# Where two convolutions stand in a scan, and where VectorE turns them: one reordering in the delta mixer

## The chip, the cores and the metric

The kernel runs on one core of a Trainium2 chip. A core has TensorE for matmuls (PE in the profile, its weight loads PEld), VectorE (DVE), ScalarE (ACT), GpSimd (POOL) and SyncE (SP), each with a queue of its own that is worked off in order, and semaphores on which an engine waits for another. The metric is the device time of one execution in microseconds (us).

## The reference

Eight layers follow each other on 32 sequences of 256 tokens with 128 channels, each with a layer norm in front and its result added back. The change touches one of them, the seventh, a delta rule mixer with 4 heads of 32 channels. What it computes, shortened:

```
q, k, v = silu(causal_conv4(x @ Wq)), silu(causal_conv4(x @ Wk)), silu(causal_conv4(x @ Wv))
beta    = sigmoid(x @ Wb)
local   = causal_conv(v, 7 taps)       # per channel
mid     = causal_conv(v, 25 taps)      # per channel
# delta rule on chunks of 32 tokens, q and k normalised, kb = k * beta
T = inverse of (1 + strictly lower part of kb k^T);  u = T (v * beta);  w = T kb
for each chunk i, in order:
    u_i = u_i - w_i S
    o_i = q_i S + mask(q_i k_i^T) u_i
    S   = S + k_i^T u_i
outs = [local, mid, delta, v]
p    = softmax(router(x, means, variances and products of outs))
y    = normalised(sum_i p_i * outs_i) @ Wo
```

## The kernel before

The mixer works on 16 units of two sequences (512 tokens) each. A unit's data lie as 128 partitions (4 heads of 32 channels) by 512 tokens, or turned in blocks of 32 as 16 blocks of 32 tokens. The loop is a software pipeline: one pass, `half_of(k, s)`, is written out for each engine by hand. In half k the engines compute the inverse and the scan of unit k, project and convolve unit k + 1, and route, mix and write back units k - 1 and k - 2. Halves 0 and 1 are unrolled, then a hardware loop of 7 rounds holds two halves each; so six joints between halves lie at the loop's jump back. A call that ends in a counter (`until(eng, counter, n)`) waits for a semaphore's count.

**TensorE** in half k: `turn_x(k + 1)` (L1863) turns the normalised input; `gram(k)` makes the products of k with the keys, 128 small matmuls as the profile counts them, and waits for `normed`; `project(0..2, k + 1)` makes v, q and k of the next unit, each four shifted matmuls 512 columns wide. `project(0, n)` overwrites the bank `Y[1]` and waits for `conv_sb` of unit n - 1. Between them lie four levels of the inverse, `level_q` and `level_d`, each waiting for VectorE; then the router's `hidden_x`, `hidden_f` and `logits`; then `apply_inverse(k)`. Behind that comes the scan over 8 chunks (two sequences at once): step c has `scan_u` (from step 1; waits until ScalarE has copied S out of step c - 1), `scan_past`, `scan_s` (to step 6; waits until ScalarE has copied u) and `scan_o`. The last `scan_o` signals `o_ps`. Nearly all of these matmuls are recorded on one line, L1856, and are told apart by their tiles.

Into the scan are woven the convolutions of unit k + 1 over shifted copies of v (`vS`, which lies in the tile `prod`): the 25 taps of the middle one as 7 groups (tile `G_midd`), summed up in `Y[1]`, and the 7 taps of the local one as 2 groups (tile `G_locd`) in `Y[2]`; a group is one matmul a head, 512 columns wide, two in the profile's count. `convolve_local` signals `conv_ps`.

**ScalarE** copies u and S in each scan step, then `take_o` (the scan's output, L2155) and `square_mixed` (L2133, L2134).

**VectorE** in half k: `take_gram(k)` (L2251 to L2258, it gives V and its transpose), then the levels' masks and sums with the features of unit k - 1 in between, `turn_qk`, `square_sums`, `shift_logits`, `normalize_x(k + 2)`, `weights` and `mix` of unit k - 1, `normalise(k + 1)` (L2223 to L2229; its end signals `normed`), `mean_squares(k - 1)` (L2329 to L2331, waits for ScalarE's squares), `weigh_v(k + 1)` (L2237 to L2240), and `turn_convs(k + 1)` (L2245, L2246), which waits for `conv_ps`, turns both convolutions out of `Y[1]` and `Y[2]`, and signals `conv_sb`.

**SyncE** issues the 16 DMAs that write the shifted copies of v; **GpSimd** takes two reciprocal roots a half and keeps a copy of x.

Of the kernel before, what the change touches and what calls it, by code (L numbers as in the profile page):

```python
# [1690 lines left out]
def delta_rule_mixer(sh, w):  # L1691
# [22 lines left out]
    with Stage(nc, "delta") as st:  # L1714
# [46 lines left out]
        def until(eng, counter, n, m=None):  # L1761

            count = counter.now(n, m)
            if not isinstance(count, int) or count > 0:
                eng.wait_ge(counter.sem, count)

        def started(n):
            return not isinstance(n, int) or n >= 0
# [13 lines left out]
        def own(h):  # L1782
            return slice(HS * h, HS * h + HS)
# [4 lines left out]
        def two(ap):  # L1788
            return ap.rearrange("p (s t) -> p s t", s=2)
# [7 lines left out]
        def spread(ap):  # L1797
            return ap.unsqueeze(len(ap.shape)).broadcast_to([*ap.shape, HS])

        with nc.Block() as block:  # L1800
# [51 lines left out]
            def _(pe):  # L1852
                ident = sh.c("ident")

                def mm(out, lhsT, rhs, start=True, stop=True):
                    return pe.matmul(out, lhsT, rhs, start=start, stop=stop, skip_group_check=True)  # L1856

                def turn_x(n):
                    until(pe, xhat_ready, n)
                    until(pe, lgT_sb, n - 3)  # L1860
                    until(pe, beta_sb, n - 1)
                    for k in range(4):
                        ins = pe.transpose(Y[0][:, col(k)], xhat[:, k, :], ident)  # L1863
                    ins.then_inc(xT_ps.sem, 1)
# [18 lines left out]
                def convolve_mid(n, groups):  # L1883

                    if 0 in groups:
                        until(pe, shifted, n)
                        until(pe, v_sb, n)
                        until(pe, h1_sb, n - 2)
                    for m in groups:
                        for b in range(NH):  # L1890
                            mm(two(Y[1][own(b), :]), w["G_midd"][:, 224 * b + 32 * m:224 * b + 32 * m + 32], vS[:, b, :, 4 * m:4 * m + T], start=(m == 0), stop=(m == 6))

                def convolve_local(n):
                    until(pe, q_sb, n)
                    for m in range(2):
                        for b in range(NH):
                            at = MID - LOCAL + 4 * m
                            ins = mm(two(Y[2][own(b), :]), w["G_locd"][:, 64 * b + 32 * m:64 * b + 32 * m + 32], vS[:, b, :, at:at + T], start=(m == 0), stop=(m == 1))
                    ins.then_inc(conv_ps.sem, 1)
# [103 lines left out]
                def project_out(n):  # L2003
                    until(pe, oT_ready, n)
                    for k in range(4):
                        ins = mm(Y[3][:, col(k)], oT[:, col(k)], w["G_wo"])
                    ins.then_inc(out_ps.sem, 1)

                def half_of(k, s):
                    route = started(k - 1)  # L2010
                    turn_x(k + 1)
                    gram(k, s)
                    project(0, k + 1, (0, 1, 2, 3))
                    level_q(k, 0)
                    project(1, k + 1, (0, 1))
                    level_d(k, 0)
                    if started(k - 2):
                        project_out(k - 2)
                    project(1, k + 1, (2, 3))
                    level_q(k, 1)  # L2020
                    project(2, k + 1, (0, 1))
                    level_d(k, 1)
                    project(2, k + 1, (2, 3))
                    level_q(k, 2)
                    project_beta(k + 1)
                    level_d(k, 2)
                    if route:
                        hidden_x(k - 1, 1 - s, k + 1)
                    level_q(k, 3)
                    if route:  # L2030
                        hidden_f(k - 1)
                    level_d(k, 3)
                    if route:
                        logits(k - 1, k + 1)
                    apply_inverse(k, s)
                    for c in range(8):
                        if c:
                            scan_u(k, s, c)
                            scan_past(k, s, c)
                        if c < 7:  # L2040
                            scan_s(k, s, c)
                        scan_o(k, s, c)
                        if c < 7:
                            convolve_mid(k + 1, (c,))
                    convolve_local(k + 1)

                for n in range(3):
                    for tau in range(TAPS):
# [149 lines left out]
            def _(vec):  # L2198
                c = Chain(vec, ch)
# [20 lines left out]
                def normalise(n, s):  # L2220

                    until(vec, rn_ready, n)
                    vec.tensor_tensor(q_t[:], q_t[:], spread(rn[:, 0]), ALU.mult)  # L2223
                    c.link(vec.tensor_tensor(k_t[s][:], k_t[s][:], spread(rn[:, 1]), ALU.mult))
                    vec.transpose(nkq[s][:, 1, :], q_t[:].rearrange("p b d -> p (b d)"))
                    c.link(vec.transpose(kT[s][:], k_t[s][:].rearrange("p b d -> p (b d)")))
                    until(vec, beta_sb, n)
                    c.link(vec.scalar_tensor_tensor(nkq[s][:, 0, :], kT[s][:], -1.0, betaB[:], ALU.mult, ALU.mult))
                    vec.transpose(nkb_t[s][:], nkq[s][:, 0, :]).then_inc(normed.sem, 1)  # L2229
# [13 lines left out]
                def turn_convs(n, s):  # L2243
                    until(vec, conv_ps, n)
                    vec.transpose(outs[s][:, 1, :], Y[1][:])  # L2245
                    vec.transpose(outs[s][:, 0, :], Y[2][:]).then_inc(conv_sb.sem, 1)  # L2246
# [71 lines left out]
                def mix(n, s):  # L2318
                    until(vec, squared, n)
                    l4 = lg[:, :, 0:4].rearrange("p b j -> p j b")  # L2320
                    c.link(vec.tensor_tensor(four(sqo[:]), four(outs[s][:]), l4.unsqueeze(3).broadcast_to([P, 4, BL, HS]), ALU.mult))
                    c.link(vec.tensor_tensor(sqo[:, 0:2, :], sqo[:, 0:2, :], sqo[:, 2:4, :], ALU.add))
                    vec.tensor_tensor(mixed[:].rearrange("p b d -> p (b d)"), sqo[:, 0, :], sqo[:, 1, :], ALU.add).then_inc(mixed_ready.sem, 1)
                    until(vec, mixed_ready, n)
                    vec.tensor_tensor(mw[:], mixed[:], per_block(w["G_mixt"], BL), ALU.mult).then_inc(mw_ready.sem, 1)
# [23 lines left out]
                def half_of(k, s):  # L2349
                    route, t = started(k - 1), 1 - s  # L2350
                    c.restart()
                    take_gram(k)
                    if started(k - 2):
                        scale_out(k - 2)
                    if route:
                        sums(k - 1, t)
                    mask_q(k, 0)
                    if route:
                        products(k - 1, t, 0)
                    grow_v(k, 0)  # L2360
                    if started(k - 2):
                        add_back(k - 2)
                    if route:
                        products(k - 1, t, 1)
                        made = c.mark(products(k - 1, t, 2))
                    mask_q(k, 1)
                    if route:
                        square_features(k - 1)
                    grow_v(k, 1)
                    if route:  # L2370
                        c.need(made)
                        product_features(k - 1, 0)
                    mask_q(k, 2)
                    if route:
                        made = c.mark(product_features(k - 1, 1))
                    grow_v(k, 2)
                    if route:
                        c.need(made)
                        finish_features(k - 1)
                    mask_q(k, 3)  # L2380
                    turn_qk(k + 1, t)
                    grow_v(k, 3)
                    square_sums(k + 1)
                    if route:
                        shift_logits(k - 1)
                    normalize_x(k + 2)
                    if route:
                        weights(k - 1)
                        mix(k - 1, t)
                    normalise(k + 1, t)  # L2390
                    if route:
                        mean_squares(k - 1)
                    weigh_v(k + 1, t)
                    turn_convs(k + 1, t)

                vec.wait_ge(prep.sem, 1)
                for n, name in enumerate(("G_wq", "G_wk", "G_wv")):
# [203 lines left out]
```

## Time and profile before

| what | value |
|---|---|
| median of 3 runs | 6250.1 us (6248.93 to 6250.95) |
| the profiled execution | 6259.31 us, span of its instructions 6257.3 us |
| TensorE busy over the span | 5451.6 us (87%) |
| VectorE busy | 3489.5 us (56%) |
| ScalarE busy | 1862.2 us (30%) |
| GpSimd busy | 601.0 us (10%) |
| the mixer, from its first matmuls to the next layer's | about 4438 to 5692 us of the span |
| one half, loop middle to its end (`turn_x` to `turn_x`) | 5125.80 to 5195.52 us |

Busy shares are means over eight layers with different limits, so the mixer is read from its own stretch. A step of the pipeline is long because engines wait for each other; which wait ends last at a joint tells what a change there is worth. "Idle before" in a row is the time for which the engine stood still ahead of it, and the name behind the arrow is what ended that; "issue" there means that no semaphore explains it.

### The profile page before, as it was taken

To read this page: it belongs to the slowest core of one execution; us is meant where nothing else is said; L and a number is where in the kernel's file an instruction comes from. 1 tells how busy PE (TensorE), PEld (TensorE's weight loads), DVE (VectorE), ACT (ScalarE), POOL (GpSimd) and SP (SyncE) were. 2 spreads that over 40 slices of the span, in tenths; PEclk is the share of its full clock that TensorE was granted. 3 is DMA by queue.
4 is the path that set the end of the run, shared out by engine and by line. 5 is a ranking of instruction groups with operands and counts; after the bars stand their busy time and mean duration, and the time that the engine had idled before them with its cause. 6 is when DMAs were issued, how large, how long until landed. Compare 5 with 4: busy or idle time off the path is not lost. (4 is left out here: it accounts for less than half of the span.)

```text
span 6257.3 us, 157742 instructions
## 1 busy us (share of the span) xinstructions
PE 5451.6 (87%) x63646; PEld 3821.3 (61%) x63710; DVE 3489.5 (56%) x6633; ACT 1862.2 (30%) x3397; POOL 601.0 (10%) x620
## 2 busy tenths in 40 slices
PE   5888879989999799999999999799777887785998
PEld 2444545448888544568888887677544444444776
DVE  4555566665555666655555555444456666665443
ACT  2333323331111233334444443222222222221222
POOL 3556500000000000000000000000011111110000
PEclk9999889998999799999999999899899999995999
DMA  3000000000000000000000000000000001000000
GB/s 96 0 0 0 0 0 0 0 0 0 0 0 0 0 0 0 0 0 0 0 0 0 0 0 0 0 0 0 16 18 18 18 20 24 19 18 0 0 0 27
DMA packets 38243, 43.48 MB, mean 7 GB/s; under 512 B 6736, under 2 KB 34608, under 8 KB 37552
## 3 DMA queue, kind: packets, MB, share of 16 engines
q1 hardware_dynamic: 32080, 27.90, 1.8%
q10 hardware_dynamic: 5856, 10.77, 0.5%
q8 instruction: 280, 4.59, 0.3%
q14 instruction: 27, 0.22, 0.0%
HBM read 14.96 MB, written 4.19 MB: 3 GB/s over the span
## 5 line engine op out<-in xcount | busy, mean ns | idle before, releaser
L1387 DVE SCALAR_TENSOR_TENSOR large_f<-large_qk_ps,large_e 128x512 f32<-128x512 f32 x257 | 177.8, 692 | 437.5 <-ACT large_e L1347 437.5
L1234 PE MATMUL large_o_ps<-large_v,large_A 128*128 128x65 f32 x3072 | 395.6, 278 | 4.1
L1234 PEld LDWEIGHTS large_o_ps<-large_v,large_A 128*128 128x128 f32 x3072 | 362.1, 191 | 38.3 <-issue 10.8
L490 ACT ACTIVATE latent_probs<-latent_ring 128x1024 f32<-128x1024 f32 x192 | 186.2, 1021 | 299.1 <-PE latent_ring L383 299.1
L1157 DVE TENSOR_TENSOR small_A<-small_scores,consts 128x1024 f32<-128x1024 f32 x128 | 155.0, 1223 | 202.9 <-PE small_scores L1023 202.9
L1023 PE MATMUL small_o_ps<-small_A,small_v_pad 128*128 128x128 f32 x2048 | 263.7, 284 | 0.0
L1023 PEld LDWEIGHTS small_o_ps<-small_A,small_v_pad 128*128 128x128 f32 x2048 | 253.5, 200 | 5.5
L584 DVE TENSOR_REDUCE latent_part<-latent_ring 128x8 f32<-128x1024 f32 x132 | 155.0, 1216 | 177.6 <-PE latent_ring L359 177.6
L1398 DVE TENSOR_TENSOR large_A<-large_scores,large_mask 128x768 f32<-128x768 f32 x256 | 242.9, 949 | 7.3 <-PE large_scores L1234 7.3
L1234 PE MATMUL large_scores<-large_f 64*128 64x256 f32 (+1 forms) x2048 | 238.2, 349 | 0.0
L1234 PEld LDWEIGHTS large_scores<-large_f 64*128 64x128 f32 x2048 | 181.3, 186 | 86.1 <-issue 74.3
L1856 PE MATMUL delta_wide_bank<-delta_xT,delta_wtap 128*128 128x512 f32 x408 | 214.0, 658 | 20.3 <-DVE delta_outs L2246 18.8
L1023 PE MATMUL small_scores<-small_q_h,small_f 32*128 32x128 f32 x2048 | 219.4, 304 | 0.6 <-DVE small_q_h L1143 0.6
L1345 ACT ACTIVATE large_neg<-large_qk_ps 128x512 f32<-128x512 f32 x257 | 153.4, 597 | 217.6 <-PE large_qk_ps L1234 217.6
L1023 PEld LDWEIGHTS small_scores<-small_q_h,small_f 32*128 32x128 f32 x2048 | 199.7, 204 | 13.9 <-issue 6.1
L1356 ACT COPY large_yT<-large_yT_ps 128x256 f32<-128x256 f32 x256 | 95.3, 372 | 357.1 <-PE large_yT_ps L1295 357.1
L402 PEld LDWEIGHTS latent_out_ps<-latent_probs,latent_v_pad 128*32 128x32 f32 x3072 | 101.3, 112 | 136.4 <-POOL latent_probs L539 111.6
L402 PE MATMUL latent_out_ps<-latent_probs,latent_v_pad 128*32 128x128 f32 x3072 | 128.5, 283 | 57.9 <-POOL latent_probs L539 57.9
L1564 PE MATMUL ffn_h_h_ps<-ffn_h_xin,F_w 128*128 128x128 f32 x1024 | 153.5, 296 | 27.4 <-DVE ffn_h_selp L1647 26.6
L1564 PE MATMUL ffn_f_h_ps<-ffn_f_xin,F_w 128*128 128x128 f32 x1024 | 150.6, 292 | 27.4 <-DVE ffn_f_selp L1647 26.6
L1841 POOL MEMSET delta_half<- 128x32 f32 x1 | 0.1, 124 | 1716.5 <-POOLq L80 1716.5
L1347 ACT ACTIVATE large_e<-large_neg 128x512 f32<-128x512 f32 x257 | 161.8, 630 | 8.1
(485 smaller groups left out, 12393.7 us busy)
## 6 DMA issues: line engine op xcount, KB each, us to landing
delta_prod<-delta_v_f SPq DMA_DIRECT2D x272, 70.0 KB
F_w<-F_w_dram ACTq DMA_DIRECT2D x2, 2048.0 KB, 20.0
out_dram<-x SPq DMA_DIRECT2D x1, 4096.0 KB, 15.9
consts<-const_dram ACTq DMA_DIRECT2D x1, 514.5 KB, 3.6
B_w1T<-B_w1T_dram ACTq DMA_DIRECT2D x1, 512.0 KB, 8.4
B_w3T<-B_w3T_dram ACTq DMA_DIRECT2D x1, 512.0 KB, 9.8
B_w2T<-B_w2T_dram ACTq DMA_DIRECT2D x1, 512.0 KB, 11.7
E_wqT<-E_wqT_dram ACTq DMA_DIRECT2D x1, 512.0 KB, 13.5
```

The source lines that it names most:

```text
L402: ins = pe.matmul(O[32 * (g % 4):32 * (g % 4) + 32, at:at + 128], v_pad[s][:, tk, GROUPS * SLOT * t + SLOT * g:GROUPS * SLOT * t + SLOT * ...
L490: act.activation(probs[u][:, 8 * p:8 * p + 8, :], pair(T_SLOT[u][p]), ACT.Exp, scale=SCALE).then_inc(expd.sem, 1)
L584: ins = vec.tensor_reduce(out, pair(S_SLOT[u][p]).rearrange("p (j r) t -> p j r t", r=4), AX.X, ALU.max)
L1023: return pe.matmul(out, lhsT, rhs, start=start, stop=stop, **k)
L1157: vec.tensor_tensor(A[:, u % 2, :].rearrange("p (b t) -> p b t", b=8), S[:, 1024 * (u % 2):1024 * (u % 2) + 1024].rearrange("p (b t) -> p ...
L1234: return pe.matmul(out, lhsT, rhs, start=start, stop=stop, **k)
L1345: act.activation(neg[:, p % 2, :], QK[:], ACT.Relu, scale=-1.0).then_inc(neg_ready.sem, 1)
L1347: act.activation(e[:, p % 2, :], neg[:, p % 2, :], ACT.Exp, scale=-1.0).then_inc(elu_in.sem, 1)
L1387: vec.scalar_tensor_tensor(f[:, p % 2, :], QK[:], 0.0, e[:, p % 2, :], ALU.max, ALU.add).then_inc(f_ready.sem, 1)
L1398: vec.tensor_tensor(A[:, p % 2].rearrange("p a (b t) -> p a b t", b=3), S[:, 1024 * (p % 2):1024 * (p % 2) + 1024].rearrange("p (a b t) -> ...
L1564: ins = pe.matmul(H[e % 2][:, P * m:P * m + P], w["F_w1"][:, w0:w0 + P], xin[:, :, e, :], start=True, stop=True)
L1856: return pe.matmul(out, lhsT, rhs, start=start, stop=stop, skip_group_check=True)
```

## The change

In the scan, steps 0, 1 and 2 each carry two groups of the middle convolution instead of one, step 3 carries the seventh, and steps 4 to 6 none. The local convolution moves from behind the scan to the end of step 3. VectorE's `turn_convs` moves from the end of the half to the place between `mix` and `normalise`. No operation is added or dropped.

```diff
@@ -2041,8 +2041,9 @@
                             scan_s(k, s, c)
                         scan_o(k, s, c)
                         if c < 7:
-                            convolve_mid(k + 1, (c,))
-                    convolve_local(k + 1)
+                            convolve_mid(k + 1, (2 * c, 2 * c + 1) if c < 3 else (6,) if c == 3 else ())
+                        if c == 3:
+                            convolve_local(k + 1)
 
                 for n in range(3):
                     for tau in range(TAPS):
@@ -2387,11 +2388,11 @@
                     if route:
                         weights(k - 1)
                         mix(k - 1, t)
+                    turn_convs(k + 1, t)
                     normalise(k + 1, t)
                     if route:
                         mean_squares(k - 1)
                     weigh_v(k + 1, t)
-                    turn_convs(k + 1, t)
 
                 vec.wait_ge(prep.sem, 1)
                 for n, name in enumerate(("G_wq", "G_wk", "G_wv")):
```

## Rows read from the trace of the kernel before

**Rows 1.** Windows, the mixer: us, busy (x) PE PEld DVE ACT POOL, clock, DMA.

```profile
4438.00:5692.00 1254.00, 965.74 (x32114) 531.65 (x32114) 756.48 (x1152) 315.42 (x589) 156.88 (x54) 0.90 0.08 19
```

**Rows 2.** The matmul helper's line, what its idle time waited for: us, times.

```profile
  DVE delta_outs L2246: 18.8, 9
```

**Rows 3.** Timeline, TensorE, from half 8 into half 9: start us, us, instructions, [idle before].

```profile
5123.68 0.33 PE L1856 MATMUL delta_chain_bank<-delta_u,delta_GA 32*32 32x32 f32 x16 [0.29 <-ACT delta_u L2145]
5123.94 1.93 PE L1856 MATMUL delta_wide_bank<-delta_prod,G_locd 128*32 128x512 f32 x16
5125.80 0.66 PE L1863 MATMUL delta_wide_bank<-consts,delta_xhat 128*128 128x128 f32 x4
5126.38 1.99 PE L1856 MATMUL delta_chain_bank<-delta_nkq,delta_kT 32*32 32x64 f32 x128
5130.74 3.67 PE L1856 MATMUL delta_wide_bank<-delta_xT,delta_wtap 128*128 128x512 f32 x8 [2.37 <-DVE delta_outs L2246]
5134.58 0.61 PE L1856 MATMUL delta_chain_bank<-delta_V,delta_N 32*32 32x32 f32 x49 [0.17 <-DVE delta_Vt L2258]
```

**Rows 4.** Timeline, ScalarE and VectorE, the same joint.

```profile
5125.08 0.62 ACT L2134 ACTIVATE delta_sq<-delta_mw 128x512 f32<-128x512 f32 x1
...
5125.73 1.22 DVE L2329 TENSOR_REDUCE delta_rm<-delta_sq 128x32 f32<-128x1024 f32 x1 [8.59 <-ACT delta_sq L2134]
...
5129.32 0.67 DVE L2245 STREAM_TRANSPOSE delta_outs<-delta_wide_bank 128x512 f32<-128x512 f32 x1
...
5130.51 1.25 DVE L2251 TENSOR_TENSOR delta_GA<-delta_chain_bank,consts 128x512 f32<-128x512 f32 x2
```

**Rows 5.** Timeline, TensorE and ScalarE, scan step 4 of half 8.

```profile
5115.80 0.33 PE L1856 MATMUL delta_chain_bank<-delta_S,delta_nwT 32*32 32x32 f32 x16
...
5116.55 0.30 PE L1856 MATMUL delta_chain_bank<-delta_u,delta_k_t 32*32 32x32 f32 x13 [0.30 <-ACT delta_u L2145]
...
5116.93 1.06 PE L1856 MATMUL delta_wide_bank<-delta_prod,G_midd 128*32 128x512 f32 x8
5117.93 0.33 PE L1856 MATMUL delta_chain_bank<-delta_S,delta_nwT 32*32 32x32 f32 x16
...
5116.19 0.21 ACT L2145 COPY delta_u<-delta_chain_bank 128x64 f32<-128x64 f32 x1 [1.18 <-PE delta_chain_bank L1856]
5116.94 0.21 ACT L2150 COPY delta_S<-delta_chain_bank 128x64 f32<-128x64 f32 x1 [0.53 <-PE delta_chain_bank L1856]
```

**Rows 6.** Timeline, TensorE and VectorE, from half 9 into half 10 (the loop's jump).

```profile
5195.52 0.65 PE L1863 MATMUL delta_wide_bank<-consts,delta_xhat 128*128 128x128 f32 x4 [2.06 <-issue]
...
5201.06 1.29 DVE L2251 TENSOR_TENSOR delta_GA<-delta_chain_bank,consts 128x512 f32<-128x512 f32 x2 [2.87 <-PE delta_chain_bank L1856]
```

**Rows 7.** Timeline, VectorE, half 8: first and last operation of `normalise`.

```profile
5113.05 0.69 DVE L2223 TENSOR_TENSOR delta_q_t<-delta_q_t,delta_rn 128x512 f32<-128x512 f32 x1
...
5116.44 0.71 DVE L2229 STREAM_TRANSPOSE delta_nkb_t<-delta_nkq 128x512 f32<-128x512 f32 x1
```

**Rows 8.** Timeline, TensorE, half 8: `apply_inverse`, scan steps 1 and 5.

```profile
5099.93 1.25 PE L1856 MATMUL delta_chain_bank<-delta_vb_t,delta_V 32*32 32x32 f32 x126
...
5101.04 1.04 PE L1856 MATMUL delta_chain_bank<-delta_V,delta_nkb_t 32*32 32x32 f32 x103
5104.09 0.39 PE L1856 MATMUL delta_chain_bank<-delta_V,delta_nkb_t 32*32 32x32 f32 x23 [2.01 <-issue]
...
5108.97 0.32 PE L1856 MATMUL delta_chain_bank<-delta_u,delta_GA 32*32 32x32 f32 x3 [0.76 <-issue]
5109.21 1.94 PE L1856 MATMUL delta_wide_bank<-delta_prod,G_midd 128*32 128x512 f32 x8
...
5118.48 0.31 PE L1856 MATMUL delta_chain_bank<-delta_S,delta_nkq 32*32 32x32 f32 x10 [0.16 <-issue]
```

**Rows 9.** Windows, half 8's scan and half 9's start; columns as in rows 1.

```profile
5108.00:5112.00 4.00, 3.03 (x62) 1.06 (x56) 3.90 (x4) 0.42 (x2) 0.00 (x0) 0.50 0.02 4
...
5132.00:5140.00 8.00, 6.21 (x210) 3.26 (x211) 7.90 (x10) 1.88 (x2) 0.00 (x0) 1.00 0.01 2
```

## The prediction

> **What bounds the kernel now.** I read the windows of the mixer's stretch first, then the waits of TensorE's matmul helper, then the timelines of TensorE, ScalarE and VectorE over one joint between two halves, then one scan step. The mixer is about a fifth of the span, and inside it no engine is full: TensorE is busy 966 of 1254 us and VectorE 756 [rows 1]. So a chain through several engines sets its time, and the reader should look for the link that each wait hangs on.
>
> The change takes away one wait. The first projection of a half waits for `turn_convs`, because it overwrites the bank that VectorE is still turning. That wait is 18.8 us in nine places [rows 2]; at 2.37 us a piece [rows 3], eight of the nine are full-sized. But what TensorE does after that projection, `level_q(k, 0)` at 5134.58, is again released by VectorE, 0.17 us after the projection's end [rows 3]. So removing the wait alone moves the idle time behind the projection. What sets the start of `level_q` is VectorE's order: `mean_squares` at 5125.73, `weigh_v` behind it, `turn_convs` at 5129.32, `take_gram` at 5130.51 [rows 4]. And `mean_squares` starts only when ScalarE's last square has started at 5125.08 and run its 0.62 us, which itself is queued behind the copy of the scan's last output (o_ps). I call the end of the scan's last matmuls, 5123.68 + 0.33 = 5124.01 [rows 3], o. `take_gram` starts at o + 6.50 and `level_q` at o + 10.57. The link is therefore: scan, o, ScalarE's squares, VectorE's three steps, `take_gram`, levels, next scan.
>
> **The change part by part, first the scan.** All convolution matmuls stay (56 middle, 32-column weights, and 16 local ones, counted as the trace counts them); none is added. They move within the scan or in front of o.
>
> One middle group holds TensorE's stream for 1.00 us (5116.93 to the next step's first matmul at 5117.93), and a step with one group takes 2.13 us (5115.80 to 5117.93) [rows 5]. In steps 0, 1 and 2 a second group comes: 3 x 1.00 = +3.00 us. There is little free room for it: the one wait left in a step is 0.30 us on `u`, which stands ahead of `scan_s` and not where the group goes.
>
> In step 3 the local convolution is added: it runs from 5123.94 to `turn_x` at 5125.80, 1.86 us [rows 3]. Before, it lay behind o, beside ScalarE's squares, where it cost the chain nothing. That cover is given up: +1.86 us.
>
> Steps 4, 5 and 6 lose their group. They don't get 1.00 us shorter, because the next `scan_u` must wait for S. ScalarE's copy of S ends at 5116.94 + 0.21 = 5117.15; TensorE answers a ScalarE copy 0.15 us after its end (5116.19 + 0.21 to 5116.55) [rows 5]. So `scan_u` can start at 5117.30 in place of 5117.93: a step of 1.50 us, 0.63 saved. 3 x 0.63 = -1.89 us, and some 0.37 us of each freed group turn into a new wait of TensorE for S.
>
> o comes later by 3.00 + 1.86 - 1.89 = 2.97 us in each half.
>
> **Behind o.** Two cases. Where the wait for `turn_convs` stands, `weigh_v` still follows `mean_squares` (which starts at o + 1.72), but `turn_convs` is gone from behind it: 5130.51 - 5129.32 = 1.19 us [rows 4]. `take_gram` starts at o + 5.31. TensorE is ready earlier: `turn_x` at o, gram over 0.58 + 1.99 us later at o + 2.57, the projection over at about o + 6.3 [rows 3]; then it waits until o + 9.38 for V, 3.1 us, where it waited 2.37 before. Balance: 2.97 - 1.19 = +1.78 us. The last half, into the tail, has the same VectorE order: nine times, +16.0 us.
>
> At the six joints where the loop jumps back, TensorE is the late one: idle 2.06 us ahead of `turn_x`, and VectorE stands idle 2.87 us until gram ends [rows 6]. There `turn_convs` was hidden, and taking it away gives nothing; but the local convolution no longer stands ahead of `turn_x`, which gives 1.86 us. VectorE keeps 2.87 - 1.86 + 1.19 = 2.2 us of slack. Balance 2.97 - 1.86 = +1.11 us; with the joint behind half 0, where VectorE has no `mean_squares`, seven times, +7.8 us.
>
> **`turn_convs` in its new place** costs nothing, by the idle time behind `normalise`: VectorE is idle 8.59 us ahead of `mean_squares` [rows 4]. It waits for the local convolution: step 3 ended at 5115.80 and now ends 3.00 + 1.86 us later, 5120.66; turning takes 1.19, and `normalise` behind it 5113.05 to 5116.44 + 0.71, 4.10 us [rows 7]: it ends at about 5126.0. Gram, which waits for it, would start at 5126.38 + 2.97 - 1.86 = 5127.5 and `mean_squares` at 5128.7. The cover is 1.5 us; if it went, gram has 2.7 us more before VectorE needs it, where `take_gram` is the later one. ScalarE's and SyncE's queues pass nothing: the shift of v waits for the convolution of the unit before, which is done half a pass earlier either way, and the DMAs are the same.
>
> **Delivery of instructions.** TensorE has idle time that no semaphore explains: 2.01 us near the end of `apply_inverse`'s 256 matmuls, 0.76 us in step 1, 0.16 us in step 5 [rows 8]. The steps without a group put 64 matmuls into 1.50 us, 43 per us, where they had 72 in 2.13, 34 per us; `apply_inverse` puts 233 into the 2.15 us ahead of its stall, 108 per us. The bounds per half are -0.76 (step 1 reaches its stall a group later, and it may be gone) and +2.01. On a line from 34 per us with 0.16 us to 108 with 2.01, 43 gives 0.39, which is 0.23 more than now: 16 x 0.23 = +3.7 us.
>
> On this the Trainium skill ("Runtime: NRT & Kernel Launch", Instruction fetch mechanics) states that instructions stream in ahead in blocks and that the cost of a block's edge is mostly hidden. By that this term would be nothing and the sum 23.8 us; the trace disagrees for dense bursts, with the 2.01 us.
>
> **Sum.** 16.0 + 7.8 + 3.7 = +27.5 us. The profiled execution took 6259.31 us, with a span of 6257.3, so it would come to 6287; the median of the runs is 9.2 us lower, 6250.1, and gives 6278.
>
> **The rivals.** *Clock.* The granted clock was 0.50, which is the 1.2 GHz level, from 5108 to 5112, some us after the 2.01 us idle, and a middle group took 1.94 us there in place of 1.06; after the 2.37 us wait it was 1.00 [rows 8, 9]. With 3.1 us of idle ahead of the levels the lower level may be granted there too. The price is bounded by nothing below and, above, by some 2 us (the 4 us of rows 9 at half speed), at eight joints 16 us: 6294. Against it: the levels wait for VectorE as well, so a part is hidden. The Trainium skill ("TensorE: Matmul & The Clock Gate", Why this matters for your kernels) warns that idle gaps between bursts take the clock down; rows 8 and 9 show both outcomes.
>
> *Relief.* The extra group of step 1 fills the stall there: 0.76 us saved in each half and no new stall later, 1.0 us better than the sum: 27.5 - 16 = 11.5, 6262. With the clock up one group earlier in half of the 16 halves (1.94 - 1.06 = 0.88 us) 7 us less, 6255. For it: the 0.76 us stands there in half 8. Against: the groups are slower in that stretch too, and I saw one half.
>
> *Gain.* o stays where it is, because the extra groups fit into waits of the scan; then the joints give 9 x 1.19 + 7 x 1.86 = 23.7 us: 6226. It decides where steps 0 to 3 have 3 us free. Rows 5 show 0.30 us in a step, on the wrong side of the group.
>
> **How the numbers follow.** Forecast 0.52; clock 0.18; relief 0.17; gain 0.10; 0.03 for others. Predicted 6278. The forecast's own range is 6262 to 6302, near the two bounds of the delivery term (23.8 - 12.2 and 23.8 + 32.2, of which I hold the last 4 us for too far); down to relief it is 6255 to 6302, which leaves out gain and a little on either side. A measurement of this kernel tells about 0.2%, 12.5 us, from no change: faster 0.10 (gain), same 0.20 (relief and the forecast's low end), slower 0.70.
>
> **What would show it.** In the profile after: steps 0 to 2 near 3.1 us, steps 4 to 6 near 1.5 with TensorE waiting for ScalarE's copy of S; the scan some 3 us longer in each half; no wait on `turn_convs` at the projection, but one of about 3 us ahead of `level_q(k, 0)`; `weigh_v` directly followed by `take_gram`; `normalise` ending ahead of gram. The prediction is wrong if the scan's steps 0 to 3 absorb their extra work, if `take_gram` follows gram at once, or if gram is found waiting for `normalise`.

## The result, and the profile after

The changed kernel took 6292.23 us (median of 7 runs, 6275.14 to 6309.01) against 6250.95 us of the kernel before (7 runs, 6248.93 to 6263.91): a ratio of 1.0065, 95% interval 1.0047 to 1.0082. It is slower, by about 41 us where 27.5 were forecast. A second timing gave 1.0067 (1.0051 to 1.0084).

The profiled execution took 6289.06 us with a span of 6287.1. The windows of the mixer, from its first instruction to its last, in two profiles each of the changed kernel and of the kernel before (in this order; columns as in [rows 1]):

```profile
4449.40:5711.90 1262.50, 977.98 (x32114) 557.90 (x32114) 752.85 (x1129) 312.43 (x585) 156.82 (x54) 0.86 0.08 19
4444.40:5733.90 1289.50, 992.97 (x32114) 564.33 (x32114) 753.25 (x1130) 312.16 (x585) 156.66 (x54) 0.85 0.08 19
```

```profile
4440.70:5682.20 1241.50, 965.74 (x32114) 531.65 (x32114) 751.29 (x1130) 312.72 (x585) 156.88 (x54) 0.90 0.08 19
4445.10:5701.40 1256.30, 966.57 (x32114) 531.07 (x32114) 751.56 (x1129) 312.49 (x585) 156.85 (x54) 0.91 0.08 19
```

The same instructions take 21.0 us longer in the first pair and 33.2 in the second, VectorE is busy as before, and the granted clock falls from 0.90 to 0.86. Read off the timelines half by half, the mixer's loop changes like this (us; o is the end of the scan's last matmuls; a scan is measured from its first `scan_o` to o, and two numbers are the two profiles; the joint behind half 0, where VectorE has no `mean_squares`, is in neither row of joints):

| mean over | before | after |
|---|---|---|
| scan, 15 halves (all but the last) | 17.54, 17.59 | 20.17, 20.26 |
| o to `take_gram`, 8 joints without a jump | 6.50, 6.50 | 5.44, 5.39 |
| o to `level_q(k, 0)`, the same 8 | 11.47, 11.29 | 9.78, 9.75 |
| o to `level_q(k, 0)`, 6 joints at the loop's jump | 13.63, 13.75 | 13.08, 13.78 |

So the scan grows by 2.65 us a half on average; the joint gives back 1.6 us where there is no jump and almost nothing where there is one. What lies between `level_q(k, 0)` and the next scan sums up to 644.3 and 657.5 us before and to 641.8 and 659.0 after: it differs between the profiles of one kernel and not between the kernels.

The scan of half 8 in the timeline of TensorE, where [rows 5] stood:

```profile
5128.23 0.33 PE L1856 MATMUL delta_chain_bank<-delta_S,delta_nwT 32*32 32x32 f32 x16
...
5129.37 1.92 PE L1856 MATMUL delta_wide_bank<-delta_prod,G_midd 128*32 128x512 f32 x16
5131.22 0.33 PE L1856 MATMUL delta_chain_bank<-delta_S,delta_nwT 32*32 32x32 f32 x16
...
5132.36 1.07 PE L1856 MATMUL delta_wide_bank<-delta_prod,G_midd 128*32 128x512 f32 x8
5133.24 1.90 PE L1856 MATMUL delta_wide_bank<-delta_prod,G_locd 128*32 128x512 f32 x16
5135.07 0.33 PE L1856 MATMUL delta_chain_bank<-delta_S,delta_nwT 32*32 32x32 f32 x16
...
5136.57 0.29 PE L1856 MATMUL delta_chain_bank<-delta_S,delta_nwT 32*32 32x32 f32 x13 [0.29 <-ACT delta_S L2151]
...
5138.06 0.30 PE L1856 MATMUL delta_chain_bank<-delta_S,delta_nwT 32*32 32x32 f32 x13 [0.29 <-ACT delta_S L2151]
...
5140.46 0.43 PE L1856 MATMUL delta_chain_bank<-delta_u,delta_GA 32*32 32x32 f32 x13 [1.31 <-issue]
```

The reader sees each part of the scan at work. Step 2 with two groups takes 5128.23 to 5131.22, 2.99 us; the local convolution 5133.24 to 5135.07, 1.83; step 4 without a group 1.50 and step 5 1.49, with `scan_u` now waiting for ScalarE's copy of S. Step 6 then loses 1.31 us to idle time that no semaphore explains. After it the clock is down (0.50 from 5140 to 5142 us): `scan_o`'s matmuls take 0.43 in place of 0.30.

The joint from half 12 into 13, TensorE and VectorE, against [rows 3, 4]:

```profile
5439.06 0.44 PE L1856 MATMUL delta_chain_bank<-delta_u,delta_GA 32*32 32x32 f32 x16 [0.20 <-ACT delta_u L2146]
5439.49 1.09 PE L1863 MATMUL delta_wide_bank<-consts,delta_xhat 128*128 128x128 f32 x4
5440.51 3.44 PE L1856 MATMUL delta_chain_bank<-delta_nkq,delta_kT 32*32 32x64 f32 x128
5443.88 3.70 PE L1856 MATMUL delta_wide_bank<-delta_xT,delta_wtap 128*128 128x512 f32 x8
5448.86 1.28 PE L1856 MATMUL delta_chain_bank<-delta_V,delta_N 32*32 32x32 f32 x128 [1.28 <-DVE delta_Vt L2259]
...
5441.22 1.22 DVE L2330 TENSOR_REDUCE delta_rm<-delta_sq 128x32 f32<-128x1024 f32 x1 [2.87 <-ACT delta_sq L2135]
...
5444.15 0.73 DVE L2241 STREAM_TRANSPOSE delta_outs<-delta_v_f 128x256 f32<-128x256 f32 x2
5444.80 1.25 DVE L2252 TENSOR_TENSOR delta_GA<-delta_chain_bank,consts 128x512 f32<-128x512 f32 x2
```

The wait for `turn_convs` at the projection is gone, `weigh_v` (L2241) is directly followed by `take_gram` (L2252) at o + 5.30, and `level_q` waits for V until o + 9.36, as worked out. Gram, however, takes 3.44 us where it took 1.99, in part at the lower clock; its window (columns as in [rows 1]):

```profile
5440.51:5443.95 3.44, 3.32 (x130) 2.99 (x129) 2.63 (x5) 2.96 (x4) 1.02 (x1) 0.63 0.02 5
```

At four of the eight joints gram ends after VectorE is ready and becomes the late one, by 0.1 to 0.4 us. And TensorE's wait ahead of `level_q`, for which some 3 us were forecast, is 1.28 us here and between nothing and 1.70 at the eight joints.

### The profile page after: what moved, and what is told of

It is laid out like the page before. It is cut to its first block and busy times, and to the rows that moved or that the text cites. A ratio compares the mean times of both kernels' runs of the same rounds, so it can differ in the third digit from the quotient of the medians.

```text
span 6287.1 us, 157806 instructions
## 1 busy us (share of the span) xinstructions
PE 5479.6 (87%) x63710; PEld 3854.9 (61%) x63710; DVE 3491.1 (56%) x6633; ACT 1863.1 (30%) x3397; POOL 601.3 (10%) x620
## 3 DMA queue, kind: packets, MB, share of 16 engines
q8 instruction: 280, 4.59, 0.3%
```

## The experiments

Each is timed against the kernel before on its own chip. The mixer's length is its window in the profile.

**TensorE's part alone.** VectorE's `turn_convs` stays at the end of the half.

```diff
-                            convolve_mid(k + 1, (c,))
-                    convolve_local(k + 1)
+                            convolve_mid(k + 1, (2 * c, 2 * c + 1) if c < 3 else (6,) if c == 3 else ())
+                        if c == 3:
+                            convolve_local(k + 1)
```

> TensorE's part of the change alone; VectorE keeps turn_convs at the end of the half. Theory (the chain behind o is VectorE's order): the scan is as long as in the changed kernel, 20.2 us on average, and at the eight joints without a jump take_gram starts at o + 6.5 again in place of o + 5.4, so the mixer is some 8 x 1.1 = 9 us longer than in the changed kernel, in all 30 to 50 us over the kernel before. Rival (TensorE's gram is the late one behind the longer scan, at o + 5.0): take_gram stays near o + 5.4 and the mixer is as long as in the changed kernel within 2 us.

Ratio 1.0084 (1.0071 to 1.0098), some 54 us; mixer 1298.80 us. The scan is 20.49 us, `take_gram` is at o + 6.50 without a jump as the theory had it, but `level_q` starts at o + 12.04, which is 5.5 us behind `take_gram` and not 4.1. The theory holds for VectorE and misses something behind it: TensorE's projection, which waits again, is slow. The fourth experiment takes that up.

**The middle convolution alone.**

```diff
-                            convolve_mid(k + 1, (c,))
+                            convolve_mid(k + 1, (2 * c, 2 * c + 1) if c < 3 else (6,) if c == 3 else ())
                     convolve_local(k + 1)
```

> Two middle groups in steps 0 to 2, one in step 3, none in 4 to 6; the local convolution stays behind the scan and VectorE as before. Theory (a step can't be shorter than its chain through u and S): steps 4 to 6 take 1.5 us, the scan is about 18.6 us on average in place of 17.5, the joints are as before, 16 x 1.1 = +18 us. Rival (only the local convolution costs): scan 17.5 us, no change within 6 us.

Ratio 1.0057 (1.0043 to 1.0071), 36 us; mixer 1265.20. The scan is 18.57 us, 1.03 longer, as the theory said, and `take_gram` without a jump at 6.55. The rival falls. But the joints are not as before: `turn_x` starts at o + 3.30 without a jump in place of 1.79, the wait at the projection is at most 1.47 us, the projection takes 3.67 us at all eight such joints, and `level_q` starts at o + 10.64 in place of 11.47 and 11.29. So this part gives something back, and 36 us are not explained by the scan and the joints. The profiled execution (6277.50) was the fastest of its five, 17 us under their median.

**The local convolution alone**, here at the end of step 6 and not of step 3.

```diff
                             convolve_mid(k + 1, (c,))
-                    convolve_local(k + 1)
+                        if c == 6:
+                            convolve_local(k + 1)
```

> One middle group a step as before; the local convolution moves from behind the scan's last step to the end of step 6, in front of o; VectorE as before. Theory (behind o it was covered by ScalarE's squares and VectorE): the scan is 1.86 us longer, 19.4 us, take_gram stays at o + 6.5 at the joints without a jump, and at the six with one it gains some 0.5 us as in the changed kernel: 16 x 1.86 - 6 x 0.5 = +27 us. Rival (it fills waits of the scan, or comes back at the joint since turn_x starts sooner): within 6 us of the kernel before.

Ratio 1.0073 (1.0059 to 1.0087), 46 us by the ratio; mixer 1282.80. The scan is 19.35 us, +1.81, and `take_gram` stays at 6.51: both as forecast. The gain at the jump did not come (`level_q` at o + 13.99). A part of the rest, 10 us, is a second cost at the eight joints without a jump. The timeline of TensorE from half 10 into 11, and then its windows (columns as in [rows 9]):

```profile
5291.57 1.99 PE L1856 MATMUL delta_chain_bank<-delta_nkq,delta_kT 32*32 32x64 f32 x128
5297.78 6.04 PE L1856 MATMUL delta_wide_bank<-delta_xT,delta_wtap 128*128 128x512 f32 x8 [4.23 <-DVE delta_outs L2247]
5303.76 1.29 PE L1856 MATMUL delta_chain_bank<-delta_V,delta_N 32*32 32x32 f32 x128
```

```profile
5291.00:5295.00 4.00, 2.56 (x139) 2.23 (x132) 2.15 (x4) 3.89 (x5) 0.50 (x1) 1.00 0.01 4
5295.00:5299.00 4.00, 1.22 (x2) 0.73 (x3) 3.93 (x9) 0.03 (x1) 2.80 (x1) 0.59 0.00 0
5299.00:5303.00 4.00, 4.00 (x6) 1.64 (x6) 3.90 (x7) 0.00 (x0) 0.00 (x0) 0.55 0.00 0
```

TensorE waits 4.23 us for `turn_convs`, the granted clock drops to its lower level, 1.2 GHz, and the projection takes 6.04 us in place of 3.67 [rows 3]. `level_q` starts when the projection ends, not when V is there. Without a jump it starts at o + 12.71 on average, 1.24 us later than in the first profile before.

**The price of that wait.** The kernel of the last experiment, with extra matmuls in the wait; their result is not used.

```diff
                     gram(k, s)
+                    for m in range(3):
+                        for b in range(NH):
+                            mm(two(Y[3][own(b), :]), w["G_midd"][:, 224 * b + 32 * m:224 * b + 32 * m + 32], vS[:, b, :, 4 * m:4 * m + T])
                     project(0, k + 1, (0, 1, 2, 3))
```

> The kernel with the local convolution alone at the end of step 6 (e4_local_only), plus three extra middle groups of matmuls (3 us) between gram and the projection, into a bank that nobody reads; their result is not used. Theory (the 4.2 us wait for turn_convs lowers the clock, so that the projection takes 6.0 us and level_q waits for TensorE): the projection takes 3.7 us, level_q starts at o + 10.6 in place of 12.7 at the eight joints without a jump, 8 x 2.1 = 17 us less there; at the six joints with a jump the three groups stand ahead of the projection and may cost up to 3 us each. Rival (the projection is slow for another reason): it stays near 6 us and nothing is gained.

In the timeline of TensorE at the same joint the projection stands at its full speed:

```profile
5301.95 2.78 PE L1856 MATMUL delta_wide_bank<-delta_prod,G_midd 128*32 128x512 f32 x24
5304.66 3.70 PE L1856 MATMUL delta_wide_bank<-delta_xT,delta_wtap 128*128 128x512 f32 x8
5308.29 1.29 PE L1856 MATMUL delta_chain_bank<-delta_V,delta_N 32*32 32x32 f32 x128
```

`level_q` starts at o + 10.68 on average, 2.03 us sooner, with 24 matmuls more in its way: the slow projection came from the idle time ahead of it (the granted clock in it is 1.00). The ratio is 1.0045 (1.0030 to 1.0060), against 1.0073 without the extra matmuls, on another chip. But these 17 us, which are what was forecast, are not clean: the mixer's window is only 3 us shorter (1279.70), at the jump `level_q` starts 0.95 us later, the scan became 2.2 us longer (21.57) and the stretch from `level_q` to the next scan 2.5 us shorter; a stall of 0.8 to 2.3 us that the profile calls "issue" now stands at the scan's first group in nearly every half.

In the kernel before the same thing happens at five of its eight waits (four in the second profile), for example from half 10 into 11:

```profile
5276.74 5.35 PE L1856 MATMUL delta_wide_bank<-delta_xT,delta_wtap 128*128 128x512 f32 x8 [2.33 <-DVE delta_outs L2246]
```

There the projection takes 5.35 us at a mean granted clock of 0.68, and `level_q` starts at o + 12.0; at the joint that I showed it took 3.67 and `level_q` started at o + 10.57 [rows 3].

**VectorE's part alone.** TensorE stays as before.

```diff
+                    turn_convs(k + 1, t)
                     normalise(k + 1, t)
                     if route:
                         mean_squares(k - 1)
                     weigh_v(k + 1, t)
-                    turn_convs(k + 1, t)
```

> VectorE's part of the change alone: turn_convs in front of normalise, TensorE as in the kernel before. Theory (turn_convs waits for the local convolution, which now ends at o + 1.8, and normalise and gram stand behind it): turn_convs ends at o + 3.1, normalise at o + 7.2, gram at o + 9.2, take_gram starts at o + 10.8 behind mean_squares and weigh_v in place of o + 6.5 without a jump, and near o + 11 in place of 9.3 with one: 8 x 4.3 + 7 x 1.5 = +45 us or a little more. Rival (the order on VectorE is of no weight by itself, its idle time takes it): within 10 us of the kernel before.

Ratio 1.0094 (1.0077 to 1.0110), 59 us; mixer 1312.50. TensorE's and VectorE's timelines, half 10 into 11, o at 5313.75:

```profile
5321.12 3.64 PE L1856 MATMUL delta_chain_bank<-delta_nkq,delta_kT 32*32 32x64 f32 x128 [4.93 <-DVE delta_nkb_t L2229]
...
5315.66 0.72 DVE L2245 STREAM_TRANSPOSE delta_outs<-delta_wide_bank 128x512 f32<-128x512 f32 x1 [11.38 <-PE delta_wide_bank L1856]
...
5320.26 0.71 DVE L2229 STREAM_TRANSPOSE delta_nkb_t<-delta_nkq 128x512 f32<-128x512 f32 x1
...
5324.81 1.29 DVE L2251 TENSOR_TENSOR delta_GA<-delta_chain_bank,consts 128x512 f32<-128x512 f32 x2 [0.30 <-PE delta_chain_bank L1856]
```

VectorE waits 11.38 us for the local convolution, gram waits 4.93 us for `normalise`, and `take_gram` starts at o + 11.06. `level_q` starts 4.1 us later than before at the eight joints, 1.6 later at the six and 6.8 later behind half 0: some 49 us, where the theory had 45. Moving the turn pays only with the local convolution in the scan, and that costs more than the turn gives.

**VectorE's order, one step of it, in the kernel before.**

```diff
                     normalise(k + 1, t)
+                    weigh_v(k + 1, t)
                     if route:
                         mean_squares(k - 1)
-                    weigh_v(k + 1, t)
                     turn_convs(k + 1, t)
```

> The kernel before with one edit: weigh_v in front of mean_squares, into VectorE's idle time ahead of it. Theory (VectorE's order behind o sets the joints without a jump): weigh_v's 2.0 us leave the chain there, take_gram at o + 4.5 in place of 6.5, the joints with a jump stay; 8 or 9 x 2.0 = 16 to 18 us faster, about 6234. Rival (the levels behind the joint take an earlier start back, because TensorE or its instructions are then late): less than 6 us faster.

6244.68 us, ratio 0.9979 (0.9969 to 0.9989): 13 us faster than the kernel before; mixer 1225.10 us. The timelines of TensorE and VectorE, half 10 into 11, o at 5254.42:

```profile
5259.15 3.67 PE L1856 MATMUL delta_wide_bank<-delta_xT,delta_wtap 128*128 128x512 f32 x8 [0.37 <-DVE delta_outs L2246]
5262.99 1.19 PE L1856 MATMUL delta_chain_bank<-delta_V,delta_N 32*32 32x32 f32 x120 [0.17 <-DVE delta_Vt L2258]
...
5257.70 0.71 DVE L2245 STREAM_TRANSPOSE delta_outs<-delta_wide_bank 128x512 f32<-128x512 f32 x1
...
5258.93 1.25 DVE L2251 TENSOR_TENSOR delta_GA<-delta_chain_bank,consts 128x512 f32<-128x512 f32 x2
```

`weigh_v` went into VectorE's idle time, `take_gram` starts at o + 4.51, and the wait at the projection is 0.37 us; the projection took 3.67 us at all eight such joints. `level_q` starts at o + 8.66 there. The scan is as before. That is what the change was reaching for, without its price. But 13 us are less than the 16 to 18 of the theory, and `level_q`, 2.8 us sooner at eight joints, had promised more still; where the rest goes is open.

> e3_weigh_first once more, for a second profile and a second timing: 13 us faster than the kernel before, ratio 0.998 within 0.0015.

6268.50 us against 6275.16 on that chip, ratio 0.9984 (0.9974 to 0.9994), 10 us by the ratio; `take_gram` at o + 4.59, the projection 3.67 us at all eight again, mixer 1247.60 us. It is the only version tried that is faster than the kernel before, twice.

**The same step in the changed kernel.**

```diff
                     normalise(k + 1, t)
+                    weigh_v(k + 1, t)
                     if route:
                         mean_squares(k - 1)
-                    weigh_v(k + 1, t)
```

> The changed kernel with weigh_v in front of mean_squares, as in e3_weigh_first. Theory (in the changed kernel gram, not VectorE's order, is the late one at most joints): take_gram moves from o + 5.4 to gram's end near o + 5.1 only, and the time is that of the changed kernel less 0 to 5 us. Rival (VectorE's order still sets the joint): 8 x 2.0 = 16 us less than the changed kernel.

Ratio 1.0056 (1.0039 to 1.0073), some 7 us under the changed kernel's 1.0067 on another chip, with intervals that overlap; mixer 1290.60. `take_gram` is at o + 4.68, right behind gram's end at 4.63, without a jump: gram is the late one there, and the rival's 16 us don't come.

**The clock behind the scan.** The changed kernel with small extra matmuls in the new waits; their result is not used.

```diff
                         if c == 3:
                             convolve_local(k + 1)
+                        if 4 <= c < 7:
+                            for b in range(NH):
+                                mm(two(Y[3][own(b), 0:256]), w["G_midd"][:, 32 * b:32 * b + 32], vS[:, b, :, 0:128])
```

> The changed kernel, plus four small extra matmuls (256 columns, eight in the profile's count, into a bank that nobody reads) at the end of steps 4, 5 and 6, where TensorE waits for S; their result is not used. Theory (the idle time of these steps lowers the granted clock, so gram and the projection behind the scan run at half speed): the steps stay near 1.5 us, the clock stays at its upper level up to the projection, gram ends at about o + 3 in place of 5.0 at the joints without a jump and some 1 us earlier at those with one, and the mixer is 0 to 10 us shorter than in the changed kernel. Rival (gram is late by instructions alone): gram's end stays at o + 5, the mixer as long or longer by the extra matmuls, 16 x 3 x 0.4 = 19 us at the most.

Ratio 1.0046 (1.0030 to 1.0063), against 1.0067 (1.0051 to 1.0084) for the changed kernel on the same chip: about 13 us less by the middle, intervals overlapping. Windows around o (5283.88) of half 10, and then the same of the changed kernel (o at 5288.20):

```profile
5280.00:5284.00 4.00, 2.67 (x130) 1.73 (x123) 2.13 (x4) 0.70 (x4) 0.00 (x0) 1.00 0.02 4
5284.00:5288.00 4.00, 4.00 (x133) 3.63 (x132) 2.30 (x5) 3.85 (x5) 0.68 (x1) 0.57 0.01 4
5288.00:5292.00 4.00, 3.60 (x8) 1.32 (x8) 3.97 (x8) 0.24 (x1) 2.62 (x1) 1.00 0.00 0
```

```profile
5284.00:5288.00 4.00, 1.96 (x112) 1.69 (x112) 2.63 (x4) 0.74 (x4) 0.00 (x0) 0.75 0.01 4
5288.00:5292.00 4.00, 3.60 (x98) 2.93 (x93) 2.01 (x4) 3.74 (x5) 0.36 (x1) 0.50 0.02 4
5292.00:5296.00 4.00, 4.00 (x68) 2.46 (x61) 3.93 (x8) 0.18 (x1) 2.94 (x1) 0.89 0.01 4
```

The clock falls later and comes back sooner; the mixer's mean rises to 0.89. Gram ends at o + 4.26 in place of 5.0 and 5.2, `take_gram` starts at 5.31 at every joint without a jump, and at the jump gram ends at 8.28 in place of 8.79 and 9.04. The clock's part is there; o + 3, as I expected for gram, was too much, and steps 4 to 6 became longer (1.71 us in place of 1.50). The mixer took 1276.30 us, between the changed kernel's two profiles.

**Both kernels once more.**

> The changed kernel as it is, for a second profile. If what the first profile shows is the change's, the mixer lasts 1262 us within 8 again, and the parts behind the joints repeat; the third layer (the small linear attention), which took 678 us there and 669 in the kernel before though nothing in it was changed, may go either way.

> The kernel before as it is, for a second profile and as a measure of how far two timings of one kernel lie apart: ratio 1.000 within 0.002, mixer 1241 us within 8.

Ratios 1.0067 and 1.0004 (0.9995 to 1.0014). The second profile of the changed kernel missed the 8 us: 1289.50 us, 27 more than the first. The kernel before differs by 14.8 (1241.50, 1256.30). The parts of the scan repeat (the table above); most of the difference lies between `level_q(k, 0)` and the next scan, 17.2 and 13.2 us. The third layer took 673.4 us in one and 673.3 in the other.

## Why the prediction was right, and where it was off

**The scan.** Forecast 2.97 us by its steps and 0.23 for instructions, 3.20; measured 2.65 over fifteen halves, 2.71 with the last one. In half 8, steps 2 to 5 came out as worked out (2.99, 1.83 for the local convolution, 1.50 and 1.49 us). The means over all halves and both profiles read otherwise (us, and the mean granted clock in four steps):

| | steps 0 to 2 | step 3 | steps 4 to 6 | step 7 | clock, step 0 | step 1 | step 6 | step 7 |
|---|---|---|---|---|---|---|---|---|
| before | 7.11 | 2.26 | 6.68 | 1.51 | 0.70 | 0.72 | 1.00 | 1.00 |
| after | 9.33 | 3.85 | 5.03 | 2.06 | 0.72 | 0.95 | 0.76 | 0.54 |

The three extra groups cost 2.2 us and not 3.00: the prediction took a step of 2.13 us, but step 1 before took 2.9 on average, much of it at the lower clock, and with a group more in step 0 the clock is up in step 1. At the other end the clock falls in steps 6 and 7. The idle time that no semaphore explains is 1.1 and 1.2 us a scan in the two profiles where it was 0.6 and 0.9: some 0.4 us more, with 0.23 forecast. In half 8 it is 1.31 us in step 6 where [rows 8] shows 0.76 and 0.16 and this row, which the prediction left out, 0.46 in step 7:

```profile
5122.95 0.29 PE L1856 MATMUL delta_chain_bank<-delta_S,delta_nwT 32*32 32x32 f32 x11 [0.46 <-issue]
```

So 16 x 2.71 = 43 us where the sum had 51.

**Joints without a jump.** VectorE saved 1.1 us (6.50 to 5.4), against 1.19 forecast, and 9 x 1.19 is close to that. What I had not priced is the clock in the kernel before: at five of its eight waits it fell and the projection, not V, set `level_q`. So the wait was worth 1.6 us a joint up to `level_q`, and 8 x 1.6 = 13 us in place of 10.7. My rival "clock" put this cost ahead of the changed kernel's levels. It lay in the kernel before; in the changed one it fell on gram (3.98 and 4.18 us on average, 2.03 and 2.13 before), where VectorE's own chain covers most of it, and at seven of the sixteen joints in two profiles on the projection (4.4 to 5.4 us).

**Joints at the jump.** This is the term that was mis-sized. I took the local convolution's 1.86 us off in front of `turn_x`, as if the wait of 2.06 us behind it [rows 6] would stay. In the changed kernel:

```profile
5210.84 0.44 PE L1856 MATMUL delta_chain_bank<-delta_u,delta_GA 32*32 32x32 f32 x16 [0.18 <-ACT delta_u L2146]
5214.73 1.11 PE L1863 MATMUL delta_wide_bank<-consts,delta_xhat 128*128 128x128 f32 x4 [3.45 <-issue]
```

The wait grew to 3.45 us, so the convolution had covered 1.4 us of it, and from o to `turn_x` only some 0.2 to 0.4 us were won. Up to `level_q` it was 0.55 in the first profile and nothing in the second, where the sum had 1.86. With the joint behind half 0, which gained nothing in the first pair and lost 1.5 us in the second, 7 x 1.86 = 13.0 us became about 1.

**The sum** by these rows is 43.4 - 12.9 - 0.9 = +30 us, and the mixer's two pairs give 21.0 and 33.2. That this lies near 27.5 is luck: the scan was 8 us under its term, and the joints at the jump gave back 12 us less than theirs. Luck, too, is the first profiled execution, 6289.06 us where 6287 was forecast: of the 30 us by which it is longer than the one before, 9.7 lie in the third layer, which was not changed. That the timings give 41 is not explained by the rows: the profiled executions of the kernel before lay 8 us above their medians (6259.31 against 6250.95, 6278.75 against 6270.53), those of the changed one 3 and 1 us below. Why they do stays open; with profiles of one kernel that lie 27 and 15 us apart, two a side do not tell 27 us from 41.

**The rivals.** *Relief* came true in part (the stall in step 1, and the clock that is up a step sooner), and was paid back in steps 6 and 7. *Gain* fell at the point that was named: steps 0 to 3 did not have 3 us free; of the 4.9 us that went in they took up 1.0. `normalise`, which could have held up gram, ended 1.3 to 3.1 us ahead of it at the eight joints of the first profile, where the working had 1.5.

## What to carry to other kernels

Work that stands behind the last link of a recurrence may be free there, under another engine's work; inside the recurrence it cost most of its time here (3.8 of 4.9 us), and work taken out of a step gives back only down to the chain through the other engines. Before moving a producer forward to free a wait, look at the order of the queue that waits: here one in-order queue held 2 us of work that could run in its idle time, and moving that gained 10 to 13 us without a price in the scan. Read a step's length over all passes before it is multiplied: one pass of sixteen hid both the slow steps and the slow projections. Price a wait of TensorE with the matmuls behind it at the lower clock, and a stall at a loop's jump together with whatever runs ahead of it.

## What the runs showed of the hardware that I had not expected

Behind a wait of 4.0 to 4.2 us on TensorE (the local convolution alone) the projection took 5.37 to 6.40 us in place of 3.67; with 0.06 to 0.38 us of wait it took 3.67 at all eight joints. The length of a wait does not decide it alone: with waits of 2.05 to 2.37 us in the two profiles of the kernel before it took 3.67 at seven joints and 5.19 to 5.37 at nine.

The stalls called "issue" go with the arrival of instructions. The two kernels' four profiles have 346 such stalls of over 0.4 us on TensorE in the mixer, and 333 of them end 1.1 to 1.8 us after a packet of 16384 bytes on the DMA queue that the profile calls "instruction" has ended; of evenly spaced instants 15% do. The mixer of the kernel before has 262 such packets beside 64228 matmuls and weight loads, 245 to a packet (queue, packets, MB, share):

```profile
q8 instruction: 262, 4.29, 1.5%
```

The stall of 1.31 us in half 8, for example, ends at 5140.46, and a packet had ended at 5139.21. The stalls move when instructions are added in front of them: with 24 more matmuls in each half, the scan's first group got one of 0.8 to 2.3 us that it had not had, and the scan went from 19.35 to 21.57 us, while the stretch ahead of it lost 2.5. So a comparison of two orders of the same matmuls carries up to some 2 us a half, from one part of it to another, that belong to neither.

The third layer, the same code in all kernels, took one of three lengths, some 4.8 us apart (668.6 to 668.9, 673.3 to 673.6, 678.1 to 678.3 us), in thirteen profiles, without regard to the kernel. The difference is TensorE's busy time: 614.8, 619.5 and 624.4 us in three of them, with VectorE's the same within 0.4.
